# Attention scores of one unit in every slot, in place of two units in every second slot

### Which function is being tuned?

```python
q = (layernorm(x) @ Wq + bq)                      # 32 heads of 128
k, v = split(ctx @ Wkv + bkv)                     # 8 heads of 128
scores = einsum('blkgd,bmkd->bkglm', q, k) * scale
attn = softmax(scores)
x = x + einsum('bkglm,bmkd->blkgd', attn, v) @ Wo + bo
x = x + layernorm(x) @ W_base.T + b_base + gated_lora(layernorm(x))
```

### What was edited?

`scored_in(u)` lists the units whose scores TensorE issues at the start of slot u. Before, odd slots had the units u + 3 and u + 4, and even slots none. After, each slot has unit u + 3. So units with an even number stay in their slot, and those with an odd number move one slot later. Nothing else is changed; the other engines' programs are the same.

```diff
         def scored_in(u):
 
-            return [v for v in (u + 3, u + 4) if unit(v)] if u % 2 else []
+            return [u + 3] if unit(u + 3) else []
```

### What did one profiled run look like?

The page is one execution under the profiler, slowest core; times in us unless marked ns, Lnnn a source line. Parts: engine busy times, 40 slices in busy tenths (PEclk is TensorE's granted clock), DMA queues, the critical chain, the costliest instruction groups (busy, mean ns, idle before and its releaser), DMA issues.

```text
span 597.2 us, 8936 instructions
## 1 busy us (share of the span) xinstructions
PE 574.1 (96%) x2790; PEld 476.8 (80%) x2790; DVE 381.0 (64%) x654; ACT 328.5 (55%) x977; POOL 283.4 (47%) x293
## 2 busy tenths in 40 slices
PE   7999999989998999999999999999999999769997
PEld 6888888868887887888788878888887888558785
DVE  3783312467686777668766866767687667866654
ACT  5345476466656556565566555565656656434421
POOL 2457797453765474246526453642465222333321
PEclk9999999999999999999999999999999999879999
DMA  8988643456534543454455345444544434421301
GB/s 284 319 222 242 220 148 118 140 176 185 148 109 139 159 140 87 140 183 117 110 147 169 97 141 160 142 111 124 172 117 112 119 111 122 127 47 43 106 35 54
DMA packets 78306, 84.28 MB, mean 141 GB/s; under 512 B 8482, under 2 KB 51490, under 8 KB 78004
## 3 DMA queue, kind: packets, MB, share of 16 engines
q1 hardware_dynamic: 78260, 83.72, 48.1%
HBM read 54.33 MB, written 29.36 MB: 140 GB/s over the span
## 4 chain that ended last, share of the span: by engine, by line
PE 76%; DVE 10%; ACT 6%; issue 3%; POOL 2%; DMA 2%; SPq 1%; ACTq 0%; DVEq 0%
PE out_ps L1268 24%; PE score_ps L1243 7%; PE qx_ps L1180 4%; PE qx_ps L1179 4%; PE qx_ps L1178 4%; PE att_ps L1178 4%; PE att_ps L1180 3%; PE att_ps L1179 3%; ACT prob L782 3%; DVE pt_lo L949 2%; PE qy_ps L1180 2%; PE qy_ps L1178 2%; PE qy_ps L1179 2%; PE score_ps L1178 2%; PE score_ps L1179 2%
## 5 line engine op out<-in xcount | busy, mean ns | idle before, releaser
L782 ACT ACTIVATE prob<-score_ps,neg_max 128x128 f32<-128x128 f32 x256 | 90.6, 366 | 153.0 <-DVE neg_max L1014 153.0
L538 POOL TENSOR_TENSOR wq_lo<-sum_q,wq_hi 128x256 fp32r<-128x256 f32 x64 | 50.5, 795 | 122.2 <-ACT wq_hi L688 122.2
L1268 PE MATMUL out_ps<-wo_hi,ot_hi 128*128 128x512 f32 x256 | 101.9, 398 | 1.2 <-POOL wo_lo L538 1.1
L1268 PE MATMUL out_ps<-wo_hi,ot_lo 128*128 128x512 f32 x256 | 100.6, 393 | 0.0
L1268 PE MATMUL out_ps<-wo_lo,ot_hi 128*128 128x512 f32 x256 | 100.2, 391 | 0.0
L538 POOL TENSOR_TENSOR wo_lo<-raw_o,wo_hi 128x512 fp32r<-128x512 f32 x32 | 44.6, 1422 | 36.1 <-ACT wo_hi L688 36.1
L949 DVE TENSOR_TENSOR pt_lo<-pt_raw,pt_hi 128x512 fp32r<-128x512 f32 x59 | 57.1, 968 | 6.1 <-ACT pt_hi L688 5.5
L1040 DVE SCALAR_TENSOR_TENSOR ot_lo<-att_ps,bias_v,ot_hi 128x512 fp32r<-128x512 f32 x64 | 46.9, 733 | 20.0 <-ACT ot_hi L795 18.8
L1268 PEld LDWEIGHTS out_ps<-wo_hi,ot_hi 128*128 128x128 f32 x256 | 48.5, 189 | 13.3 <-POOL wo_lo L538 2.1
L538 POOL TENSOR_TENSOR wq_lo<-raw_q,wq_hi 128x256 fp32r<-128x256 f32 x48 | 41.5, 874 | 35.5 <-ACT wq_hi L688 35.5
L1268 PEld LDWEIGHTS out_ps<-wo_hi,ot_lo 128*128 128x128 f32 x256 | 48.3, 189 | 10.9
(11 more groups left out here) (194 smaller groups left out, 1293.7 us busy)
## 6 DMA issues: line engine op xcount, KB each, us to landing
pt_kept<-turned SPq DMA_DIRECT2D x256, 64.0 KB, 1.8
pt_raw<-pt_kept SPq DMA_DIRECT2D x64, 256.0 KB, 2.7
raw_q<-in_wq SPq DMA_DIRECT2D x32, 256.0 KB, 3.5
raw_o<-in_wo SPq DMA_DIRECT2D x32, 256.0 KB, 3.4
v_kept<-vst SPq DMA_DIRECT2D x16, 256.0 KB, 4.4
k_kept<-kst SPq DMA_DIRECT2D x12, 256.0 KB, 3.4
ctx_raw<-in_ctx_t SPq DMA_DIRECT2D x8, 256.0 KB, 5.7
raw_v<-in_wv SPq DMA_DIRECT2D x8, 256.0 KB, 5.1
```

What stands on the lines that cost most here:

```text
L538: return nc.gpsimd.tensor_tensor(dst, a, b, ALU.subtract)
L782: last = nc.scalar.activation(prob[:, h, :], score_ps[:, par, h * P:(h + 1) * P], ACT.Exp, bias=neg_max[:, par, h:h + 1], accum_out=exp_su ...
L1268: ins = nc.tensor.matmul(out_ps[:, :], s[:, par, cols], m[:, h, :], start=(h == 0 and i == 0), stop=(h == H - 1 and i == 2))
```

### How long did it take before?

| what | value |
|---|---|
| median of 3 runs | 599.22 us |
| profiled execution: its time / its span | 599.32 us / 597.2 us |
| mean granted TensorE clock | 0.991 |
| TensorE matmul busy (PE) | 574.1 us, 96% |
| VectorE busy (DVE) | 381.0 us, 64% |
| ScalarE busy (ACT) | 328.5 us, 55% |
| GpSimd busy (POOL) | 283.4 us, 47% |
| score matmuls (`score_ps`) on the chain that ended last | 7% of the span |

### Did it help?

Change in run time: -0.33%.

The kernel is faster by a third of a percent: 596.96 us (594.93 to 599.42, 20 runs) against 598.59 us (597.05 to 601.03, 20 runs) before. The ratio is 0.9967, with a 95% interval of 0.9955 to 0.9979, so between 1.3 and 2.7 us are gained, about 2.0. The prediction had 600.8 us, slower. The profiled execution after took 595.58 us (span 593.5), that of before 599.32 (597.2).

A forecast was written before the change was run, and what follows sets the result against it. TensorE, busy for 96% of the span, was taken to set the time: 599.2 + 2.2 (block edges) - 0.6 (slack) = 600.8 us, range 598.4 to 602.6; faster 0.18, within 0.2% 0.29, slower 0.53.

The forecast's parts named there:

- TensorE bounds the kernel: Whole kernel: TensorE sets the time, busy for 96% of the span, waiting only 3.6 us between 170 and 490 us.
- an edge of 0.09 us: First wide matmul after a score block: 0.32 us, not 0.23; 32 more edges, some 24 counting, about 2.2 us.
- the entrance as free: Start of a score block on TensorE: entered without loss, 0.23 us after the matmul before it.
- the 15 edges outside waits: Score block edges on TensorE: those falling into waits cost nothing, each other one 0.09 us.
- the 0.4 us waits in each group's first slot stay: Even slot opening each group: most 0.4 us waits stay, as TensorE's work between chain start and wait is unchanged.
- slack gives back 0.6 us: TensorE's waits: odd slots 0.85 us shorter, even slots as much longer; 0.6 us credited, about zero in the tail.
- The way to the other side: Strongest faster case: shorter odd slots cut groups' first waits, and shorter tail idle spares slow matmuls; 597.5 us.
- the 0.85 us credited: Slot 8's wait, in the faster case: its chain starts 0.85 us earlier, removing 0.85 of the 1.62 us.
- the tail's stretches at half clock: Tail, in the faster case: a shorter idle stretch spares the 0.63 us matmuls after 531 us, about 2 us.

### Why was the prediction wrong?

The main cause of the gain: scores that moved from odd into even slots fill or shorten short waits of TensorE at the two ends of the attention stage, and cutting the blocks in two costs nothing. In the tail, the 0.90 us of scores of two units (57 and 63) now stand in front of two short waits, of `project` for `ot_lo` in slot 54 and of the router matmul for `za_stack` in slot 60. Both waits vanish: the two stretches around them took 14.13 in place of 14.60 us and 26.24 in place of 26.81, together 1.04 us less. With only the units from 52 on moved the kernel was 0.5 to 2.2 us faster, and with all odd units moved but 9, 57 and 63 both waits were back. In the first group, TensorE's wait for `pt_lo` at the attend of slot 8 fell from 1.62 to 0.39 us, and with only the units up to 11 moved the kernel was 0.6 to 2.3 us faster. This second part is less firm: in one of three executions that still scored the first units in pairs, that wait was short (0.38 us) as well.

- **That TensorE bounds the kernel, and that only its waits and its own work count:** right. The gains that the traces place lie in TensorE's waits.
- **That each block of scores has an edge of 0.09 us, 2.2 us in all:** wrong, and this is the step that failed. A block is followed by a wide matmul that holds the engine 0.32 us in place of 0.23; the prediction took this as the whole price and the entrance as free. But the entrance gains as much as the exit loses. 8 passes take 0.81 us and 16 take 1.70, so the eight passes more take 0.89, 0.111 us each. At that pace 8 passes would be 0.89 us; a block is 0.08 us shorter than that to its end, and the wide matmul behind it 0.09 us longer. One block length alone (1.70 us for 16 passes) can't show this. Two blocks of four matmuls cost 1.80 us against 1.79 for one of eight. With the units 12 to 51 alone moved, 20 blocks more, the kernel took 599.57 us against 599.55, where the 15 edges outside waits would have cost 1.4. The weight loads in the trace fit a shift of one load: the block's first starts with the wide matmul in front (both at 291.97 us), and the load for the second wide matmul behind starts 0.08 us after the first of them, where it else starts with it. That the loads are the reason was not tested.
- The Trainium skill, page "TensorE: Matmul & The Clock Gate", section "LDWEIGHTS (loading the stationary operand)", gives a weight load as its columns divided by 1.2, in ns: an estimate of 107 ns for 128 columns. The 111 ns from pass to pass agree with a pace set by weight loads; the loads themselves are recorded at 0.19 us, and overlap.
- **That the 0.4 us waits in each group's first slot stay:** right. Five of five are 0.40 us after as before. The chain behind them starts at the attend of an even slot, and TensorE's work between is the same. The long middle, slot 8 to slot 48, took 272.99 us before and 272.83 after.
- **That slack gives back 0.6 us:** undersized; with the edges at nothing, slack gave the whole gain of about 2.0 us. The prediction looked at the long waits of the tail, between which a unit's scores only move (3.75 and 5.48 us became 4.64 and 3.54, and the stretch with both took 38.81 us in place of 38.51), and not at the two short ones of 0.18 and 0.48 us. The shorter a wait, the more surely 0.90 us of work in front of it removes it whole.
- **The way to the other side, 597.5 us:** near in time (596.96), in part by luck. The terms that it lists add up to 5.7 us, and with the 2.2 us of edges they give 595.7 and not 597.5. The wait of 1.62 us did fall, but by more than the 0.85 us credited and for another reason in the main: VectorE reached `pt_lo` in slot 7 ahead of GpSimd's addition of bo, and took 0.82 us there in place of 1.57. An earlier start of `pt_lo` in its slot gave the other 0.49 us. With the additions moved away and the scores still in pairs, `pt_lo` took 0.68 us and the wait was 0.73. The waits of 0.4 us stayed, and the tail's stretches at half clock were not spared: the one behind the wait for `xn_lo` is there after as before (529.1 to 532.3 us, granted clock 0.50).

With the edge at 0.01 us, the prediction's own sum would have been 599.2 + 0.3 - 0.6 = 598.9; with the two short waits of the tail (1.04 us) and the wait of slot 8 (1.23 us, in the executions that have it) in place of the 0.6, 597.2 to 598.5. From the 598.59 us that 20 runs gave for the kernel before, the same terms give 596.6 to 597.9, against 596.96 measured.

What stays open: how often the kernel before has the long wait in slot 8. With the early units in pairs throughout it was 1.62, 1.61 and 0.38 us in three executions; in the four in which some or all of them were moved it was 0.38 to 0.41 us. And TensorE's wait in slot 0, which the trace before has at 1.13 us and that after has not, follows the landing of one transfer (`pt_raw`, 5.8 us from issue before, 4.6 after). This transfer was issued 16.1 to 16.2 us behind the first scores in all eight executions, with the first units in pairs or not. Its landing varied from 4.4 to 6.1 us with them in pairs and from 4.6 to 5.4 without, so chance and schedule can't be told apart there. With units 9, 57 and 63 alone moved the first units are in pairs, and the kernel was 1.8 to 4.1 us faster even so: that gain doesn't hang on the first units being moved.

### What carries over to other kernels?

The edge of a block of small matmuls is to be priced from two block lengths, by their difference, and not from what is seen on leaving one: what one end loses the other may have gained. When work of a bound engine is spread more evenly, list all its short waits, and ask which of them the moved work now stands in front of; here two waits of 0.18 and 0.48 us were worth 1.04 us, and the 32 blocks more cost next to nothing. A wait doesn't change when TensorE has as much work as before between the start of the wait's chain and its end: five of 0.40 us stayed, and only the one of 1.62 us, whose chain met another engine's work, changed.

### What was not expected of the hardware?

Two instructions on VectorE and GpSimd that meet in time lengthen one another by who came first: `pt_lo` took 1.57 us behind the start of the addition, 0.82 ahead of it and 0.68 without it, and the addition took 1.74 us behind `pt_lo` and 1.30 ahead. Who led by 0.2 to 0.3 us decided 0.75 us of `pt_lo`'s time, and with it of a bound engine's wait. Among three executions that score the first units alike, in pairs, the addition was first in two and `pt_lo` in one.

TensorE's granted clock fell to 0.50, its level of 1.2 GHz, for stretches of the tail in every execution, and not behind the same waits. Windows of the trace before (us, then busy times of the engines; the three last columns are the granted clock, the share of the DMA engines and GB/s):

```profile
514.40:521.00 6.60, 2.87 (x19) 1.97 (x18) 5.80 (x9) 3.46 (x7) 3.19 (x3) 1.00 0.32 79
521.00:531.40 10.40, 4.96 (x27) 4.18 (x27) 7.87 (x15) 4.43 (x15) 5.70 (x5) 0.91 0.23 52
531.40:535.00 3.60, 3.55 (x8) 2.82 (x9) 1.92 (x6) 1.51 (x8) 0.00 (x0) 0.50 0.00 0
```

and of that after:

```profile
511.00:517.60 6.60, 1.98 (x12) 1.09 (x10) 5.41 (x8) 3.46 (x7) 3.19 (x3) 0.82 0.34 79
517.60:521.60 4.00, 3.98 (x11) 3.23 (x12) 2.36 (x5) 3.40 (x12) 0.26 (x1) 0.50 0.00 0
529.10:532.30 3.20, 3.12 (x7) 2.48 (x8) 1.56 (x5) 1.51 (x8) 0.02 (x1) 0.50 0.00 0
```

After the change the engine was busy for 1.98 us of the 6.60 that end with the wait of 4.64 us, and what followed ran at the half clock for 4 us, where a wide matmul starts 0.43 us behind another in place of 0.23. Before, it was busy for 2.87 us of the like stretch and went on at full clock. With the units from 52 on alone moved, the same wait of 4.64 us was followed by a wide matmul at full pace, but the clock fell there too, 0.7 us later (0.54 from 520.30 to 523.50 us). Nor does the length of the wait settle it: a wait of 3.75 us was followed by full clock before, and by half clock with the units 9, 57 and 63 alone moved (0.50 from 521 to 523 us). The stretch from slot 54 to slot 58, with both long waits, took 38.35 to 39.26 us in four executions with the tail's units in pairs, and 38.27 to 39.06 in four with some or all of them moved. So whether the change costs some of its gain in this way can't be told from these runs.
